# Expert stage: low up-products on the two row halves, two banks for spread gates, gate products in one run

**Profiler page.** One profiled execution on the slowest core, in us unless ns is written; L12 is line 12 of the kernel. 1 busy time (PEld: TensorE's weight loads), 2 busy tenths in 40 slices (PEclk: granted clock), 3 DMA queues, 4 the chain that ended last, 5 costly groups with the idle time before them and its releaser, 6 DMA issues. The chain is left out here.

```text
span 830.2 us, 20509 instructions
## 1 busy us (share of the span) xinstructions
PE 751.3 (90%) x5954; PEld 602.2 (73%) x5954; DVE 619.2 (75%) x1518; ACT 495.0 (60%) x1160; POOL 279.7 (34%) x411
## 2 busy tenths in 40 slices
PE   6989655689999993899999999999969999999996
PEld 3668555577888882566666666666649999999996
DVE  1786888287888883478777877878747888888886
ACT  4872444266667671667777777777655555555553
POOL 3442664202222224444424242434121223222322
PEclk9999755599999997799999999999969999999999
DMA  9920244413222222112121111111100111111111
GB/s 180 197 45 2 48 101 100 89 24 68 60 59 56 52 55 66 53 40 58 40 57 38 52 43 49 46 47 38 24 20 17 34 28 28 32 34 28 28 37 31
DMA packets 105124, 43.70 MB, mean 53 GB/s; under 512 B 92375, under 2 KB 104235, under 8 KB 105084
## 3 DMA queue, kind: packets, MB, share of 16 engines
q1 hardware_dynamic: 104484, 43.11, 23.5%
q10 hardware_dynamic: 312, 0.08, 0.1%
q0 software_dynamic: 288, 0.02, 0.0%
HBM read 23.51 MB, written 13.37 MB: 44 GB/s over the span
## 5 line engine op out<-in xcount | busy, mean ns | idle before, releaser
L1411 ACT ACTIVATE attn<-at_scores 96x768 f32<-96x768 f32 x128 | 99.7, 803 | 29.4 <-PE at_scores L1333 27.1
L1453 DVE TENSOR_TENSOR xm_low<-at_xm,xm_high 128x384 fp32r<-128x384 f32 x128 | 65.4, 553 | 65.1 <-ACT xm_high L1404 65.1
L105 POOL TENSOR_TENSOR ln_variance<-ln_power,norm_consts 96x4 f32<-96x4 f32 x64 | 12.6, 198 | 275.5 <-DVE ln_power L99 275.5
L1342 PE MATMUL at_ax<-attn,x_tokens 96*64 96x384 f32 x512 | 95.5, 493 | 0.3 <-ACT attn_sum L1435 0.3
L1150 DVE TENSOR_TENSOR gated<-hidden,ex_gate 128x384 f32<-128x384 f32 x128 | 68.5, 550 | 22.7 <-PE ex_gate L1035 19.7
L1674 PE MATMUL la_y<-down_low,hidden_high 128*128 128x256 f32 (+1 forms) x384 | 82.8, 297 | 0.0
L1674 PE MATMUL la_y<-down_high,hidden_high 128*128 128x256 f32 (+1 forms) x384 | 78.2, 285 | 0.5 <-DVE chosen_output L1815 0.5
L1674 PE MATMUL la_y<-down_high,hidden_low 128*128 128x256 f32 (+1 forms) x384 | 77.8, 284 | 0.0
L1113 ACT ACTIVATE hidden<-ex_up,up_bias 128x384 f32<-128x384 f32 x128 | 69.2, 580 | 10.0 <-PE ex_up L1027 7.1
L1458 DVE COPY attn_x<-at_ax 128x384 f32<-128x384 f32 x128 | 67.8, 551 | 5.1 <-PE at_ax L1342 2.7
L1815 DVE TENSOR_REDUCE chosen_output<-la_y 128x64 f32<-128x512 f32 x96 | 66.2, 690 | 7.2 <-PE la_y L1693 2.1
(11 more groups left out here) (206 smaller groups left out, 1968.5 us busy)
## 6 DMA issues: line engine op xcount, KB each, us to landing
image<-in_x SPq DMA_DIRECT2D x8, 441.0 KB
xs<-ln_high SPq DMA_DIRECT2D x32, 96.0 KB, 2.3
xs<-ln_low SPq DMA_DIRECT2D x32, 96.0 KB, 2.3
xn_dram<-ln_out SPq DMA_DIRECT2D x32, 96.0 KB, 1.7
xt_dram<-ln_turned SPq DMA_DIRECT2D x64, 48.0 KB, 2.0
wq_raw<-xt_dram SPq DMA_DIRECT2D x32, 96.0 KB, 2.4
wk_raw<-xt_dram SPq DMA_DIRECT2D x32, 96.0 KB, 2.5
x_tokens<-xn_dram SPq DMA_DIRECT2D x32, 96.0 KB, 2.0
```

What stands on the lines that cost most here:

```text
L1342: last = nc.tensor.matmul(ps_x[BANK_OF[b]][side(s), 0:CH * T], xt[q][:, b * D:(b + 1) * D], attn[b][:, s * CH * T:(s + 1) * CH * T], start ...
L1411: nc.scalar.activation(attn[b][:, :].rearrange("p (s n) -> p s n", s=2), ps_s[b % 2][0:T, :].rearrange("p (s n) -> p s n", s=2)[:, :, 0:CH ...
L1453: nc.vector.tensor_tensor(ml[q][:, at], ps_m[:, bank(s)], mh[q][:, at].bitcast(F32), ALU.subtract).then_inc(xm_low, 1)
```

**Starting point.**

| | before |
|---|---|
| time, median of 3 (lowest to highest) | 834.18 us (830.72 to 835.03) |
| profiled execution: time, span | 832.38 us, 830.2 us |
| busy in the span: TensorE matmul, VectorE, ScalarE | 751.3, 619.2, 495.0 us |
| stretch 240 to 260 us of the expert stage: TensorE, VectorE, ScalarE busy | 20.00, 17.26, 13.83 us of 20.00 |
| granted TensorE clock in that stretch | 1.00 |
| expert stage: first up-product starts, last ends about | 165.1 us, 310.7 us |

**Computes.**

```python
for e in range(E):                       # E = 8 experts, 64 -> 64 -> 64
    h = jax.nn.gelu(tokens @ w1[e] + b1[e], approximate=False)
    y = h @ w2[e] + b2[e]
    out = out + combine[:, e:e + 1] * y  # combine: two gates per token, else 0
```

**Patch.**

- The low pass takes only the high part of x (64 rows). Chunks are made in pairs: the first chunk's low pass runs on rows 0 to 63, the second's on rows 64 to 127 against `x_copy`, a copy of the high part that a new load on the load queue puts there for each step, ahead of the gates. The product of the two low parts is left out.
- Up-products have four banks (before: two), spread gates two (before: four). The first up-product of a step waits for the gates and the copy together.
- TensorE's order in a step: up-pair 0, residual, turn-back, down, spreads 0 and 1, up-pair 1, turn, spreads 2 and 3.
- ScalarE copies the expert sum ahead of the Gelus of chunks 2 and 3. VectorE multiplies by the gates four times in a row, after the norm's operations and the update of `h`.

```diff
@@ -933,16 +933,17 @@
         xn = [scratch(f"ln3_out{i}", [T, GB * D]) for i in range(2)]
         xt = [scratch(f"ln3_turned{i}", [128, GH]) for i in range(2)]
         gate = [scratch(f"gate_stage{i}", [128, GT], F32R) for i in range(RING)]
+        x_copy = [scratch(f"rounded_again{i}", [128, GT], F32R) for i in range(RING)]
         hidden = scratch("hidden", [128, CH * GT])
         gated = [scratch(f"gated{i}", [128, CH * GT]) for i in range(2)]
         y = [scratch(f"expert_sum{i}", [128, GH]) for i in range(2)]
-        ps_up = [pb(f"ex_up{i}", [128, 512]) for i in range(2)]
-        ps_gate = [pb(f"ex_gate{i}", [128, 512]) for i in range(CH)]
+        ps_up = [pb(f"ex_up{i}", [128, 512]) for i in range(CH)]
+        ps_gate = [pb(f"ex_gate{i}", [128, 512]) for i in range(2)]
         ps_down = pb("ex_down", [128, 512])
         ps_misc = pb("ex_misc", [128, 512])
         gate_cleared = sem("ex_gate_cleared")
         score_split = sem("score_split")
-        gate_loaded = [sem(f"ex_gate_loaded{i}") for i in range(RING)]
+        inputs_loaded = [sem(f"ex_inputs_loaded{i}") for i in range(RING)]
         upped = sem("ex_upped")
         gate_spread = sem("ex_gate_spread")
         activated = sem("ex_activated")
@@ -960,7 +961,7 @@
         cols = lambda t, c: t[:, c * GT:(c + 1) * GT]
         side = lambda s: slice(s * D, (s + 1) * D)
         of_half = lambda ap, s: ap.rearrange("p (m s t) -> p m s t", s=2, t=T)[:, :, s, :]
-        loads_of = lambda g, r: (g - r) * (64 // RING) + 64
+        loads_of = lambda g, r: (g - r) * (80 // RING) + 80
         C = P["choice"]
         LAST = B // QB - 1
         late_gates = ps_misc[:, 256:256 + 2 * T]
@@ -974,11 +975,13 @@
                 def load(g, r, edge):
                     if at_least(edge, -2, RING):
                         sp.wait_ge(downed, g - (RING - 1))
+                    sp.dma_start(x_copy[r][D:2 * D, :].bitcast(F32), P["xs"][0:D, bass.ds(g * GT, GT)].bitcast(F32)
+                                 ).then_inc(inputs_loaded[r], 16)
                     for at in (0, GATE_COPY):
                         for i in range(2):
                             sp.dma_start(gate[r][at + i * NE:at + (i + 1) * NE, :].bitcast(F32),
                                          P["gates"][i, bass.ds(g, 1)].rearrange("o e b t -> (o e) (b t)")
-                                         ).then_inc(gate_loaded[r], 16)
+                                         ).then_inc(inputs_loaded[r], 16)
 
                 def body(g, r, edge):
                     q = r % 2
@@ -1018,21 +1021,24 @@
 
             @block.tensor
             def _(pe):
-                def up(g, c, edge):
+                def up(g, r, p, edge):
+                    if at_least(edge, 0, 1):
+                        pe.wait_ge(activated, (g - 1) * CH + 2 * p + 2)
+                    if p == 0:
+                        pe.wait_ge(inputs_loaded[r], loads_of(g, r))
+                    x = P["xs"][:, bass.ds(g * GT, GT)]
+                    at = [slice((2 * p + s) * 128, (2 * p + s + 1) * 128) for s in range(2)]
+                    for s in range(2):
+                        nc.tensor.matmul(ps_up[2 * p + s][:, 0:GT], P["up_high"][:, at[s]], x, start=True, stop=False)
+                    nc.tensor.matmul(ps_up[2 * p][:, 0:GT], P["up_low"][0:D, at[0]], x[0:D, :], start=False,
+                                     stop=True).then_inc(upped, 1)
+                    nc.tensor.matmul(ps_up[2 * p + 1][:, 0:GT], P["up_low"][D:2 * D, at[1]], x_copy[r][D:2 * D, :], start=False,
+                                     stop=True).then_inc(upped, 1)
+
+                def spread(g, r, c, edge):
                     if at_least(edge, 0, 1) or c >= 2:
-                        pe.wait_ge(activated, g * CH + (c - 1))
-                    x = P["xs"][:, bass.ds(g * GT, GT)]
-                    nc.tensor.matmul(ps_up[c % 2][:, 0:GT], P["up_high"][:, c * 128:(c + 1) * 128], x,
-                                     start=True, stop=False)
-                    nc.tensor.matmul(ps_up[c % 2][:, 0:GT], P["up_low"][:, c * 128:(c + 1) * 128], x,
-                                     start=False, stop=True).then_inc(upped, 1)
-
-                def spread(g, r, c, edge):
-                    if c == 0:
-                        pe.wait_ge(gate_loaded[r], loads_of(g, r))
-                    if at_least(edge, 0, 1):
-                        pe.wait_ge(gated_ready, (g - 1) * CH + (c + 1))
-                    nc.tensor.matmul(ps_gate[c][:, 0:GT], P["sel"][:, c * 128:(c + 1) * 128], gate[r][:, :],
+                        pe.wait_ge(gated_ready, g * CH + (c - 1))
+                    nc.tensor.matmul(ps_gate[c % 2][:, 0:GT], P["sel"][:, c * 128:(c + 1) * 128], gate[r][:, :],
                                      start=True, stop=True).then_inc(gate_spread, 1)
 
                 def residual(g, r, edge):
@@ -1083,21 +1089,26 @@
 
                 def body(g, r, edge):
                     q = r % 2
-                    for c in range(CH):
-                        if c == CH // 2 and edge == 3:
-                            pe.wait_ge(updated, 1)
-                            choice_turn(nc, pe, C, P, LAST, late_gates)
-                        if c == CH // 2 and within(edge, 1):
-                            residual(g - 1, (r - 1) % RING, edge)
-                        if within(edge, 0):
-                            up(g, c, edge)
-                            spread(g, r, c, edge)
+                    if within(edge, 0):
+                        up(g, r, 0, edge)
+                    if edge == 3:
+                        pe.wait_ge(updated, 1)
+                        choice_turn(nc, pe, C, P, LAST, late_gates)
+                    if within(edge, 1):
+                        residual(g - 1, (r - 1) % RING, edge)
                     if within(edge, 2):
                         turn_back(g - 2, q, edge)
                     if within(edge, 1):
                         down(g - 1, (r - 1) % RING, edge)
+                    if within(edge, 0):
+                        spread(g, r, 0, edge)
+                        spread(g, r, 1, edge)
+                        up(g, r, 1, edge)
                     if within(edge, 4):
                         turn(g - 4, q, edge)
+                    if within(edge, 0):
+                        spread(g, r, 2, edge)
+                        spread(g, r, 3, edge)
 
                 for _ in range(WARM_UP):
                     nc.tensor.matmul(ps_misc[:, :], P["up_high"][:, 0:128], P["up_high"][:, :], start=True, stop=True)
@@ -1110,7 +1121,7 @@
                     act.wait_ge(upped, n + 1)
                     if at_least(edge, 0, 1):
                         act.wait_ge(gated_ready, n - 3)
-                    nc.scalar.activation(cols(hidden, c), ps_up[c % 2][:, 0:GT], ACT.Gelu,
+                    nc.scalar.activation(cols(hidden, c), ps_up[c][:, 0:GT], ACT.Gelu,
                                          bias=P["up_bias"][:, c:c + 1]).then_inc(activated, 1)
 
                 def body(g, r, edge):
@@ -1125,14 +1136,14 @@
                         choice_high(nc, act, C, LAST, late_gates)
                     if within(edge, 3):
                         norm_square(nc, act, L, g - 3, 1 - q)
-                    if within(edge, 0):
-                        hidden_chunk(g, 2, edge)
-                        hidden_chunk(g, 3, edge)
                     if within(edge, 1):
                         act.wait_ge(downed, g)
                         if at_least(edge, 3, 0):
                             act.wait_ge(turned_back, g - 2)
                         nc.scalar.activation(y[1 - q][:, :], ps_down[:, 0:GH], ACT.Copy).then_inc(copied, 1)
+                    if within(edge, 0):
+                        hidden_chunk(g, 2, edge)
+                        hidden_chunk(g, 3, edge)
                     if within(edge, 4):
                         act.wait_ge(turned, g - 3)
                         if at_least(edge, 6, 0):
@@ -1147,7 +1158,7 @@
                     dve.wait_ge(gate_spread, g * CH + (c + 1))
                     if c == 0 and at_least(edge, 0, 2):
                         dve.wait_ge(downed, g - 1)
-                    nc.vector.tensor_tensor(cols(gated[q], c), cols(hidden, c), ps_gate[c][:, 0:GT],
+                    nc.vector.tensor_tensor(cols(gated[q], c), cols(hidden, c), ps_gate[c % 2][:, 0:GT],
                                             ALU.mult).then_inc(gated_ready, 1)
 
                 def body(g, r, edge):
@@ -1156,18 +1167,13 @@
                     if summed:
                         norm_sum(nc, dve, L, h_at(g - 3), 1 - q)
                         norm_centre(nc, dve, L, h_at(g - 3), g - 3, 1 - q)
+                    if edge == 3:
+                        choice_low(nc, dve, C, LAST, late_gates)
                     if scaled:
                         if at_least(edge, 6, 0):
                             dve.wait_ge(turned, g - 5)
```

(10 more changed lines are left out.)

**Effect.** Change in run time: +3.0%.

The changed kernel took 857.41 us (median of 4 runs, 857.21 to 858.09) against 834.12 us, a ratio of 1.0303 with a 95% interval of 1.0282 to 1.0325: 23 us slower. The profiled execution took 857.32 us, its span is 855.4 us (before: 830.2).

The account below looks back on a forecast made before the run. TensorE was taken as the bound of the steady expert stage, step 4.51 us; a ring of waits made the new step 4.35, 0.16 saved in some 31 steps, 5 us, with about 0.5 lost at the start: 829 us, range 822 to 835.5.

Parts of the forecast that it names:

- TensorE is the bound in the steady stage: Steady expert stage: TensorE busy 20.00 of 20 us (240 to 260 us), VectorE 17.3, ScalarE 13.8; a step takes 4.51 us.
- A pair shares one slot of 0.17 us, so a step loses 0.34: Low up-products on TensorE: two pairs, as in the attention stage, give at most 4.17 us a step, 11 us in 32.
- The ring of waits closes in 4.3 to 4.4 us: Second up-pair, two Gelus, ScalarE's tile copy, turn-back, down-products, two spreads: 4.2 us plus about 0.1 for handovers; 4.35 taken.
- the other, put at 4.1 to 4.3 us: VectorE's ring in a step: two spreads, four products and five norm operations, about 4.1 to 4.3 us.
- The way named as the strongest to the other side: Four gate products, two gate banks: spreads, up-pairs, Gelus wait in turn; step 4.65 us, about 839 us; slower had chance 0.17.
- The copy of x is issued two steps ahead and should hide: Load of each step: the extra copy, 96 KB within the chip, should hide, being issued two steps ahead.
- About 0.5 us lost at the start: Start of the expert stage: the first up-product now waits for all loads, about 0.5 us lost.

**Why the prediction was wrong.**

The prediction was 829 us in a range of 822 to 835.5 (its own terms, 834.2 less 5.0 plus 0.5, give 829.7); the kernel took 857.41 against 834.12.

**The main cause.** A step (four images, 32 steps in the stage) took 4.51 us. The change brought two floors, times that a step can't go below, and each alone lies above that. (A regular step is one of the steady stage that is not every fourth.)

- TensorE's passage between whole-array and half-array products: in the otherwise unchanged kernel two lone 64-row products took the step from 4.51 to 5.30 us and the kernel to 855.9 us. With pairs that gives 4.51 - 0.34 + 0.79 = 4.96, an estimate, against the 4.99 that a regular step of the changed kernel showed. From 240 to 300 us the profile lists no wait of TensorE for VectorE there, so in a regular step it is this floor that holds.
- The new order with two gate banks: with whole products and without the extra load it takes 4.77 us a regular step and 5.3 in every fourth, and 847.9 us against 832.5, 15 us more. In that kernel the last spread of every step waits for VectorE, 0.17 us in the step shown.

The two don't add up in a regular step, as the higher one covers the lower. With the pairs alone taken out again 13.5 of the 23 us stay; on top of the new order the pairs cost 9.3 us (848.15 to 857.41) where they were meant to save 11. What the pairs cost in the old order was not run, nor were the order, the two banks and the gate products in a row tried apart.

**"TensorE is the bound in the steady stage."** Right for the kernel before: 80.00 of 80.00 us busy from 220 to 300 us. But the kernel with the lone half products, at 5.30 us a step, shows 80.00 of 80.00 as well: a lone half product shows 0.44 us, and the next product starts 0.37 us after it, so the durations cover the idle weight loads, and a full busy share says nothing here on how much of it is work.

**"A pair shares one slot of 0.17 us, so a step loses 0.34."** This is the step that failed, in its sign. The pair does run side by side. But its 0.17 was read in the attention stage inside a run of pairs, where the form doesn't change; the way in and out wasn't priced. A like cost was there to be read in the kernel before: weight loads idle 0.18 us at the first down-product and 0.28 at the first product after them, with no releaser. Measured, a passage there and back costs 0.395 us, and two of them 0.79: by that the term is +0.45 us a step, not -0.34. On top of the new order, whose step was longer already, it was +0.22 (4.77 to 4.99). The Trainium skill, TensorEngine Tiling (Array Packing), Key Properties, says: "Changing tiling mode (not just tile) drains the TensorE". By that rule the trace agrees: it has 0.19 us of idle at the way in and at the way out of a single 64-row product. That idle time is all that the profile shows of the mechanism.

**"The ring of waits closes in 4.3 to 4.4 us."** This failed too. That a ring of waits would set the step was right for the new order with whole products, but the wrong rings were summed. One went through the turned tile's copy, the turn-back and the Gelus; the other, put at 4.1 to 4.3 us, held two spreads, four gate products and five norm operations. The one that closed goes through VectorE and back into TensorE's order: spread, two gate products, the last spread, up-pair 0, residual, turn-back, down, spread. With whole products it measured 4.76 us. No sum of the prediction had it, nor two of its handovers: 0.54 us from a spread's start to the gate product, and 0.29 from the last spread to the up-product. Had a pair saved its full 0.17, this ring would still be at about 4.6 (worked out): the change had nothing to win with this order. The way named as the strongest to the other side, gate products in a row and two gate banks making a step of 4.65 us and 839 us, had this mechanism; with whole products it measured 4.77 us and 847.9 us.

**"The copy of x is issued two steps ahead and should hide."** Put alone into the kernel before, with the first up-product waiting for it, it cost 9.2 us (843.79 against 834.64): the load queue issues without a pause, its round is 4.96 us where it was followed, and the step became 4.82 on average. In the changed kernel, whose step is 4.99, it is hidden in regular steps: with whole products they are 4.77 us with the load and without it. It shows in the one step that waits for loads, in the profiled executions 8.63 us against 6.33 before; with whole products that step is 8.51 with the load and 6.22 without.

**"About 0.5 us lost at the start."** The first copy of the expert sum came 2.1 us later, at 175.1 us against 173.0. The first up-product waited 1.95 us for the loads, where before the first chunk's two up-passes ran at once and the first spread waited 0.52. TensorE's granted clock was 0.50 (1.2 GHz) ahead of the stage in both kernels; before, it was 1.00 from 168 us on, and in the changed kernel it was still 0.50 from 170 to 172 us. What each of the two took was not separated.

**Not foreseen at all**: 0.5 us in every fourth step, where the loop of four steps turns. It is in all four kernels that have the new order (0.4 to 0.5), with pairs or whole products, with the load or without, and neither in the kernel before nor in the one with lone half products. That it comes of the last spreads, which hold TensorE's queue back until the gate products of the same step are done, is argued only.

**What to carry to other kernels.**

Price a packed matmul with its way in and out: here about 0.4 us for each stay in the half form, more than two slots of 384 columns, so that, by these numbers and where TensorE sets the step, a run of fewer than three pairs loses (an estimate: two pairs save 0.34, three 0.51). Read the price ahead of the change, from the idle time of the weight loads with no releaser where forms already alternate. When a change gives up double buffering (four banks to two), add up the ring through the other engine from start to start of rows, handovers included, before counting what the saved work is worth.

**What the runs showed of the hardware that was not expected.**

- A single 64-row product, with nothing on the other half, pays for the passage too: 0.395 us there and back, the same in every step (5.30 us).
- The residual's products on 64 columns of one side follow whole products with no such idle time: in the changed kernel's step from 240 us they start 0.11 us after the product of 192 columns ahead of them, and the turn-back's products (96 columns) come 0.08 us behind them. The down-products, which alternate between both column sides, have 0.18 us of it at the way in. What makes the difference was not tried.
- The issue of one 96 KB copy within the chip holds the load queue for 0.55 us, plus about 0.2 to the next issue; a step's eight issues take 4.4 to 5 us, with the DMA engines only 0.29 to 0.32 busy.
